# A decoder layer on one core: the causal mask added by VectorE with the row maxima instead of by a TensorE product

**Profiler page.** How to read it: one execution, slowest core, us unless ns; L and a number is a source line. 1 busy time by engine, 2 the same in 40 slices (tenths; PEclk the granted TensorE clock), 3 DMA queues, 4 the chain that set the end, 5 groups by cost and what they waited for, 6 DMA issues and landing times.

```text
span 1108.0 us, 17485 instructions
## 1 busy us (share of the span) xinstructions
PE 966.7 (87%) x5345; PEld 725.7 (65%) x5345; DVE 679.5 (61%) x1381; ACT 495.9 (45%) x1689; POOL 574.1 (52%) x541
## 2 busy tenths in 40 slices
PE   6997799999979889989889898989678789799975
PEld 3656567777757657667667665767456567588765
DVE  1246366667688697678687679777353762244431
ACT  1222155655555455554545454555353353244540
POOL 1111354555567675766666758676366675133330
PEclk8877699999999999999999999999888799899998
DMA  9994146665524423523433444431111222023326
GB/s 282 253 253 139 34 138 204 195 194 174 153 81 113 135 81 96 159 80 87 129 114 96 136 134 110 118 95 49 39 48 49 59 68 58 1 82 91 102 71 229
DMA packets 79354, 130.97 MB, mean 118 GB/s; under 512 B 10624, under 2 KB 47936, under 8 KB 79264
## 3 DMA queue, kind: packets, MB, share of 16 engines
q1 hardware_dynamic: 62800, 82.76, 27.3%
q0 software_dynamic: 16464, 47.10, 13.7%
HBM read 71.98 MB, written 41.06 MB: 102 GB/s over the span
## 4 chain that ended last, share of the span: by engine, by line
PE 46%; POOL 20%; issue 16%; DVE 12%; DMA 3%; ACT 2%; SPq 0%; POOLq 0%; DVEq 0%; ACTq 0%
PE ps L1377 41%; POOL qa L625 6%; POOL p L630 4%; PE ps L1537 2%; POOL hs L675 2%; DMA qs<-qt 2%; DVE qt L847 2%; DVE nmax L853 1%; PE ps L1755 1%; POOL wo L697 1%; DVE ps L1064 1%; DVE qa L844 1%; PE ps L1779 1%; POOL mw L689 1%; POOL v L658 1%
## 5 line engine op out<-in xcount | busy, mean ns | idle before, releaser
L630 POOL TENSOR_TENSOR p<-p,pinv 128x512 f32<-128x512 f32 x128 | 133.1, 1040 | 203.9 <-DVE pinv L860 203.7
L1226 ACT ACTIVATE p<-ps,nmax 128x128 f32<-128x128 f32 x512 | 181.2, 368 | 122.3 <-DVE nmax L853 121.2
L625 POOL TENSOR_TENSOR qa<-qa,qs 128x512 f32<-128x512 f32 x128 | 163.6, 1278 | 49.5 <-DMA qs<-qt 49.4
L1377 PEld LDWEIGHTS ps<-ka,qa 128*128 128x128 f32 x1024 | 140.6, 199 | 3.8
L1377 PE MATMUL ps<-ka,qa 128*128 128x128 f32 x1024 | 138.7, 280 | 0.0
L844 DVE TENSOR_TENSOR qa<-ps,rope 128x512 f32<-128x512 f32 x128 | 87.0, 679 | 79.3 <-PE ps L1377 79.0
L1240 ACT ACTIVATE oTh<-ps 128x256 fp32r<-128x256 f32 x128 | 49.1, 384 | 188.1 <-PE ps L1377 188.1
L1537 PE MATMUL ps<-ident,p 128*128 128x128 f32 x512 | 83.6, 287 | 53.4 <-POOL p L630 53.1
L1377 PE MATMUL ps<-qn1h,mw 128*128 128x512 f32 x256 | 118.5, 463 | 11.7 <-DVE qt L847 8.0
L1537 PEld LDWEIGHTS ps<-ident,p 128*128 128x128 f32 x512 | 58.6, 143 | 94.0 <-POOL p L630 77.0
L1226 ACT ACTIVATION_READ_ACCUMULATOR p<-ps,nmax 128x1 f32 x512 | 104.9, 205 | 0.0
(11 more groups left out here) (230 smaller groups left out, 1988.9 us busy)
## 6 DMA issues: line engine op xcount, KB each, us to landing
mw<-mws POOLq DMA_DIRECT2D x24, 1024.0 KB, 5.5
hs<-hrow SPq DMA_DIRECT2D x64, 258.0 KB, 8.8
qs<-qt SPq DMA_DIRECT2D x256, 64.0 KB, 2.0
wo<-wos POOLq DMA_DIRECT2D x24, 512.0 KB, 4.1
mws<-mw SPq DMA_DIRECT2D x8, 1024.0 KB, 8.2
raw_m<-in_head SPq DMA_DIRECT2D x8, 896.0 KB, 6.3
raw_v<-in_head SPq DMA_DIRECT2D x8, 640.0 KB, 6.5
rows<-hs SPq DMA_DIRECT2D x39, 129.0 KB, 2.1
```

The lines of the kernel that those rows point to most:

```text
L625: pool.tensor_tensor(query, query, qs[:, job % 2, :], ALU.subtract).then_inc(q_set, 1)
L630: pool.tensor_tensor(p[:, n % 2, :, :], p[:, n % 2, :, :], pinv[:, n % 2, :].unsqueeze(2).to_broadcast([128, HG, S]), ALU.mult).then_inc(s ...
L1226: last = act.activation(p[:, n % 2, hd, :], bank(S_BANK + n % 2)[:, hd * S:hd * S + S], ACT.Exp, bias=nmax[:, n % 2, hd:hd + 1], accum_out ...
L1377: return pe.matmul(out, lhsT, rhs, start=start, stop=stop, **kw)
```

**Old kernel.**

| what | value |
|---|---|
| median of three runs | 1115.09 us (1111.41 to 1115.64) |
| profiled execution | 1109.87 us, span 1108.0 us, mean granted clock 0.928 |
| TensorE matmul busy | 966.7 us (87%) |
| VectorE busy | 679.5 us (61%) |
| ScalarE busy | 495.9 us (45%) |
| GpSimd busy | 574.1 us (52%) |

**Task.**

```python
q = rms_norm(hidden_states @ q_a_w, q_a_ln_w) @ q_b_w          # 32 heads, 128 + 64 each
...
scores = (jnp.einsum('bqhd,bkhd->bhqk', q_pass, k_pass) + jnp.einsum('bqhd,bkd->bhqk', q_rot, k_rot)) * scale
causal = jnp.tril(jnp.ones((S, S), dtype=bool))                # S = 128
scores = jnp.where(causal[None, None], scores, jnp.finfo(scores.dtype).min)
p = jax.nn.softmax(scores, axis=-1)
out = jnp.einsum('bhqk,bkhd->bqhd', p, v).reshape(B, S, NH * DV)
return out @ o_w
```

**Change tried.** Before, TensorE multiplied a bf16 identity with the bf16 mask, repeated for four heads, into the scores' bank, and the four scores' products were accumulated on it. Now each product starts its own part of the bank, and VectorE adds the f32 mask in place, head by head, with one instruction that also accumulates the row maximum. A short VectorE instruction negates the four maxima after a wait on the last of them. The two casts to bf16 go, and the f32 mask lives through attention.

```diff
-        maskb = sb(att, "maskb", [128, S], BF16)
-        identb = sb(att, "identb", [128, 128], BF16)
+        maskf = sb(att, "maskf", [128, S])
...
+        rmax = sb(att, "rmax", [128, 2, HG])
...
             def negative_max(n):
                 dve.wait_ge(s_done, n + 1)
                 now(dve, p_done, n - 1)
-                dve.tensor_reduce(nmax[:, n % 2, :],
-                                  bank(S_BANK + n % 2).rearrange("p (h k) -> p h k", h=HG),
-                                  AX.X, ALU.max, negate=True).then_inc(max_done, 1)
+                for hd in range(HG):
+                    part = bank(S_BANK + n % 2)[:, hd * S:(hd + 1) * S]
+                    last = dve.tensor_tensor_reduce(part, part, maskf[:, :], 1.0, NEG, ALU.add, ALU.max,
+                                                    accum_out=rmax[:, n % 2, hd:hd + 1])
+                last.then_inc(masked, 1)
+                dve.wait_ge(masked, n + 1)
+                dve.tensor_scalar(nmax[:, n % 2, :], rmax[:, n % 2, :], -1.0, None, ALU.mult).then_inc(max_done, 1)
...
-            act.activation(maskb[:, :], maskf[:, :], ACT.Copy)
-            act.activation(identb[:, :], ident[:, :], ACT.Copy).then_inc(cast_set, 1)
...
                 out = bank(S_BANK + n % 2)
-                mm(out, identb[:, :], maskb[:, :].unsqueeze(1).to_broadcast([128, HG, S]), True, True)
                 for j in range(HG):
                     part = out[:, j * S:(j + 1) * S]
-                    last = mm(part, qa[:, par, j, b * S:(b + 1) * S], ka[:, key], False, True,
-                              skip_group_check=True)
+                    last = mm(part, qa[:, par, j, b * S:(b + 1) * S], ka[:, key], True, True)
                 last.then_inc(s_done, 1)
```

More of the change, by code:

```diff
@@ L245, in decoder_program @@
         raw_v = sb(att, "raw_v", [128, HG, VCOL])
-        maskf = sb(att, "maskf", [128, S])
         qaw = sb(att, "qaw", [128, KT, 128 + 2 * QR2])
@@ L260, in decoder_program @@
         raw = qa
-        LATE = 16 + 128 + 2 + 3 * BC + 4 * S + TOK + B * KVLR + 2 * HG * CH + 4 * CH + 6 * HG + 4 * HG * S + 4 * NP * D + 4 * NP * CH
+        LATE = 16 + 128 + 2 + 3 * BC + 4 * S + TOK + B * KVLR + 2 * HG * CH + 4 * CH + 8 * HG + 4 * HG * S + 4 * NP * D + 4 * NP * CH
         QUERY = 3 * TOK + 4 * HB * 128
@@ L311, in decoder_program @@
         const_set, iota_set, fill_set = sem("const_set"), sem("iota_set"), sem("fill_set")
-        cast_set = sem("cast_set")
+        masked = sem("masked")
         (pmean_done, pxc_done, psq_done, pvar_done, pstat_set, prinv_set, lvar_done, lstat_set, lrinv_set, pr_done, pxn_done, qproj_done, kproj_done,
@@ L1567, in _ @@
             pe.wait_ge(raw_set, NCH)
-            pe.wait_ge(cast_set, 1)
             for job in range(LEAD):
```

**Predicted.** The prediction took VectorE's loop to bound light steps and the recurrence's VectorE work to bound full ones. First chunk 0 to +8 us (middle taken), +26 us and +6 us were summed as +38 us: 1152 us, range 1112 to 1195 us.

**Effect.** Slower: a run takes 5.0% more time than it did.

The changed kernel takes 1170.78 us (1167.73 to 1174.22) against 1115.37 us (1111.41 to 1116.2): a ratio of 1.0502, 95% interval [1.0467, 1.0537], or 55 us more. The profiled execution took 1173.6 us, its span is 1171.8 us and its mean granted clock 0.914.

A forecast was written before the change was run, and what follows sets the result against it.

The forecast's parts named there:

- the first 32 steps: First chunk of attention: steps gain nothing from the change, 0 to +8 us together.
- steps full of the recurrence: Other three chunks: about 35 of 96 steps, VectorE filled by the recurrence, each about 0.75 us longer, +26 us.
- the removed 51.8 us of TensorE: 128 mask products of 405 ns in attention; removal worth up to 0.4 us a step where TensorE alone sets it.
- the light steps of 3.79 us: Attention steps without projections, 3.79 us between VectorE reciprocals; the maxima's reduction starts 1.53 us after the first reciprocal.
- the loop of maxima, exponentials, reciprocal and queries: In light attention steps, the next reciprocal waits for exponentials that wait for the maxima; 3.79 us becomes 4.55 us.
- the new maxima: VectorE in each attention step: 4 x 0.30 + 0.15 + 0.1 for the wait, 1.45 us, about +0.75 us a step.
- the 61 others: Remaining steps of the three later chunks: between -0.2 and +0.4 us each, about +6 us together.
- the mean step of 4.8 us: Mean attention step in the first chunk; the longer loop of 4.55 us was put at about this length.
- the two full steps that the prediction cited: Attention from 483.21 to 497.71 us: two steps of over 7 us, VectorE idle for one 0.74 us gap.
- the negation costs 0.15 us: Small VectorE negation of the four maxima, priced from a 128x2 pass of 151 ns.
- The way to the other side: Passes nearer 200 ns, maxima +0.3 us, loop under TensorE's step, light steps give back 0.3 us: 1095 us; faster 0.16.

**Why the prediction was right, and where its steps were not.**

The prediction said 1152 us, 1112 to 1195 us, and slower. It came out slower, at 1170.78 us against 1115.37 us, 55 us more where the prediction gave its sum as 38 us. Its terms, 4 us for the first 32 steps, 26 us for steps full of the recurrence and 6 us for the others, add up to 36 us. With the negation by a reduction, so without collisions, the kernel took 1150.07 us and these three groups grew by 5.0, 18.8 and 12.9 us. That their sum is so near the forecast is in part luck, as the last two miss in opposite directions.

**The main cause.** VectorE gets about 0.7 us more work in each of the 128 steps of attention, between the scores and the exponentials: four accumulating passes and a short negation in place of one 692 ns reduction. That cost 39 us: with these passes, a negation that does not collide and a TensorE product of the old shape kept, the kernel took 1.0353 times the time before, at a granted clock of 0.921 to 0.930 against 0.925 to 0.935. A plain reduction of 0.69 us added ahead of the maxima of the kernel before cost the same, 1.036, so nothing particular to the passes is needed. The delay of the exponentials is only part of it: with the same reduction added behind the maxima the kernel still took 1.0286 times the time, 32 us more. What the place decides is where the time goes. The 33 shortest steps, nearly all of 3.79 us, grew by 22.9 us with the reduction ahead and by 2.5 us with it behind, of 42.9 and 32.1 us from the first reciprocal to the last.

The second cause is the form of the negation: as a scalar multiplication it collides with GpSimd, and replaced by a reduction it gave back 21 us, from 1170.78 to 1150.07 us. The removed product gave back only 4 to 5 us: without it, and nothing in its place, the kernel took 0.996 of the time, 0.9938 to 0.9982. 39 and 21 less 5 make the measured 55 us; the 5 us are the least sure of these, as beside the longer maxima the product's price lies within the spread of the runs.

**That the removed 51.8 us of TensorE give back little.** Right. The product's 405 ns stood in every step, but the light steps of 3.79 us did not move without it; a loop through VectorE and ScalarE sets them. TensorE's busy share of 84 to 99% in attention hides that.

**That the loop of maxima, exponentials, reciprocal and queries goes from 3.79 to 4.55 us.** Right, with 4.45 to 4.49 us measured. Two terms in it were a little high. The prediction priced the new maxima at 1.45 us, with 0.30 us for a pass. A timeline of the changed kernel shows how passes follow each other and when the next instruction starts:

```profile
231.77 0.30 DVE L854 CUSTOM_DVE_ANT_0 ps<-ps,maskf 128x128 f32<-128x128 f32 x1
...
232.31 0.33 DVE L854 CUSTOM_DVE_ANT_0 ps<-ps,maskf 128x128 f32<-128x128 f32 x1
...
232.56 0.33 DVE L854 CUSTOM_DVE_ANT_0 ps<-ps,maskf 128x128 f32<-128x128 f32 x1
...
232.98 0.17 DVE L858 TENSOR_SCALAR nmax<-rmax 128x4 f32<-128x4 f32 x1
```

The last two passes start 0.25 us apart though each record reads 0.33 us: for instructions whose records overlap the distance of starts is the price, not the mean duration. First pass to end of the negation is 1.38 us.

**That the first 32 steps grow by 0 to 8 us.** They grew by 8.6 us, just over the upper edge. With the negation by a reduction it was 5.0 us.

**That 35 steps full of the recurrence grow by 0.75 us each, +26 us, and the 61 others by about 6 us together.** This step failed in where it put the time. Behind the first 32 steps, 34 steps had VectorE idle for under 0.5 us in the kernel before. With the colliding negation taken out (a reduction in its place) they grew by 18.8 us, 0.55 us each, and the 61 others by 12.9 us. Counted by length instead, 33 light steps alone, over all chunks, grew from 122.6 to 144.1 us, +21.5 us, of +36.7 us from the first reciprocal to the last. The prediction had compared the loop's 4.55 us with the mean step of 4.8 us. A mean over 3.79 us and 5.5 us steps says nothing of either; each kind has to be compared with its own limit. And the two full steps that the prediction cited, 7.35 and 7.15 us long, are 7.35 and 7.32 us in that kernel. The end of the first one, before and then with the colliding negation taken out:

```profile
487.36 1.97 DVE L926 TENSOR_TENSOR ps<-e,pp 128x512 f32<-128x512 f32 x1
489.36 0.69 DVE L928 TENSOR_TENSOR e<-pp,ps 128x512 f32<-128x512 f32 x1
```

```profile
507.59 1.10 DVE L929 TENSOR_TENSOR ps<-e,pp 128x512 f32<-128x512 f32 x1
508.72 0.69 DVE L931 TENSOR_TENSOR e<-pp,ps 128x512 f32<-128x512 f32 x1
509.33 0.68 DVE L1059 TENSOR_TENSOR e<-e,ps 128x512 f32<-128x512 f32 x1
509.93 0.17 DVE L863 RECIPROCAL pinv<-rsum 128x4 f32<-128x4 f32 x1
```

The maximum of two SBUF tiles (`ps<-e,pp`) lasted 1.97 us in the kernel before and 1.10 us here, although it takes 0.69 us in the changed kernel where GpSimd is idle. Both times GpSimd was at one of its two subtractions when it began, and it ended 0.57 to 0.58 us after the second of them. So VectorE was not working all the time that its record shows: the instruction was held up, and in the later kernel it was held up less. The 0.87 us that it gave back took the maxima's 0.7 us in. The opposite happened too: in the kernel with the colliding negation taken out one step of each later chunk went from about 6.1 to 8.0 us; in one of the three, a scan over two SBUF tiles took 2.48 us instead of 1.22 us.

**That the negation costs 0.15 us.** This term was mis-sized: 0.49 us on average, 62.7 us in all against the 22 us of an undisturbed one. The estimate took the duration of another scalar instruction, which reads PSUM. This one reads and writes SBUF. In 72 of 128 steps it began while GpSimd had an instruction under way, and in 38 of these it was held up, to between 0.46 and 2.85 us. One began at 328.11 us, stood through the rest of a DMA issue and two subtractions of GpSimd, and ended 40 ns after the second. The same four numbers negated by a reduction also began beside a GpSimd instruction in 72 steps and took 156 to 159 ns in every one. The Trainium skill, page "SBUF — State Buffer", section "Who interferes with whom", says that `tensor_scalar` can enter a mode that needs the port pair shared with GpSimd, that `tensor_reduce` never does on this chip, and that whoever issues first gets the pair for its whole instruction while the other blocks fully. The traces agree on the two forms: at most 159 ns for the reduction, up to 2850 ns for the scalar form. On the order they do not, by the starts that they record: the negation of 328.11 us began ahead of both subtractions (328.51 and 329.51 us) and still stood through them.

**The way to the other side.** Passes of 200 ns, a loop under TensorE's step and a return of 0.3 us in light steps were to give 1095 us. The passes came near, about 260 ns from start to start, but light steps return nothing even with the short reduction kept and the mask product left out, so that way was closed.

What stays open: the negation by a reduction gave back 21 us of the kernel's time and 26.2 us within attention, of 40.9 us of collisions, and which collisions were on the path was not taken apart step by step. The scalar negation added alone to the kernel before, 1.0184, mixes its collisions with its plain length. Which held-up instructions of the recurrence gave how much back, over all steps, is not known either.

**What to carry to other kernels.**

Before work is moved from a busy engine to a less busy one, find what sets each kind of step: here taking 51.8 us off the engine with 87% was worth 5 us, and 0.7 us a step on the one with 61% cost 39 us. For a tiny VectorE instruction between SBUF tiles while GpSimd works, prefer a form that does not wait for GpSimd, here a reduction with a negated result; four numbers can cost 2.85 us. Moving added work behind the critical result, here behind the maxima, kept the light steps at 3.79 us but still cost 2.9%, since in the chunks with the recurrence many steps had no room either: the first chunk, without it, grew by 0.6 us, the other three by 8.8 to 11.8 us.

**What the runs showed of the hardware.**

- A VectorE instruction that waits for GpSimd does not always get its turn between two GpSimd instructions that follow at once. In 14 of the 38 long negations it stood through at least one that began after it: the one of 2.72 us through two subtractions. In 5 it ended with the one that it had met, though another followed at once; the runs do not show what decides. Its record counts the wait as busy time, so a long record of a small shape is the sign of it; the median beside the maximum (171 and 2850 ns) shows it, the mean hides it.
- An accumulating pass over 128x128 in PSUM with a mask from SBUF came about every 0.26 us (0.19 to 0.33 us between starts), its accumulator's read included; the records alone, 315 and 127 ns, would give 0.44 us.
- A recurrence's instructions with two SBUF inputs changed their duration with their phase against GpSimd. In the changed kernel the maximum of two tiles took 0.69 us in the three steps of attention where GpSimd was idle and 1.51 us in the three where it was subtracting. In the kernel before, GpSimd was at work beside all six, and it took 1.52 to 2.99 us. The groups over the whole kernel, before and after, show 1965 and 1231 ns. Such changes gave back part of what the change cost, and a sum of instruction times does not foresee them.

```profile
L926 DVE TENSOR_TENSOR ps<-e,pp 128x512 f32<-128x512 f32 x8 | 15.7, 1965 | 0.1
```

```profile
L929 DVE TENSOR_TENSOR ps<-e,pp 128x512 f32<-128x512 f32 x8 | 9.9, 1231 | 0.1
```
